# A fused adaLN, attention and sparse FFN kernel: the comparison that marks the chosen experts takes its second operand from PSUM, and the four engine orders change

## The edit

The function `highest` names four columns of PSUM beside the logits. For groups 0 to 2, `logits` writes each row's highest logit there with one more reduction, ahead of the one into `lmax`. `chosen` was a tensor_scalar of the marks in SBUF against a constant (not less than 3e38); it is now a tensor_tensor of the same marks against the row's highest logit in PSUM (greater than). All four orders differ. The diff, with the lines of the orders shown that the text below speaks of:

```diff
 TENSOR_PLAN = """
-i0 i2 i1 z0 z10 z1 n0 z2 z3 q0 z6 z4 p0 a0 a1 a2 a3 p2 n1 z7 b0 q1 p1 s0 s1 s2 a4 z5 a5 s3 a6 a7 w0 n2 a8 a9 w1
...
+i1 i2 i0 z0 z10 z1 n0 z2 z3 z6 q0 z4 z7 a0 a1 a2 a3 n1 p2 p1 p0 b0 q1 s0 s1 a4 a5 z5 s2 a6 s3 a7 n2 w0 a8 a9 w1
...
 SCALAR_PLAN = """
-z0 z1 j0 j1 z3 q0 z6 z4 z11 n1 a2 q1 e0 z9 z5 e1 e2 e3 c0 n2 z12 a3 z8 q2 e4 e5 n3 e6 e7 e8 e9 e10 q3 e11 e12
...
+z0 z1 j0 z3 j1 z11 z6 q0 z4 z9 n1 a2 q1 e0 z5 e1 e2 n2 e3 c0 z12 a3 q2 z8 e4 e5 n3 e6 e7 e8 e9 q3 e10 e11 e12
...
 VECTOR_PLAN = """
-j0 z0 j1 z1 a0 a1 g1 z3 u0 u1 z10 g2 v1 s0 s1 s2 s3 q0 n1 b0 g3 q1 s4 s5 z5 s6 s7 s8 s9 s10 s11 n2 b1 x0 q2 s12
-s13 s14 n3 s15 s16 i8 s17 i9 s18 s19 s20 i10 s21 s22 s23 s24 b2 i11 g4 s25 s26 s27 s28 s29 z6 x1 g5 s30 s31 s32
-i20 s33 i21 s34 s35 i22 i23 s36 s37 n4 s38 s39 q3 b3 m0 c0 x2 g6 n5 h0 m1 c1 h1 i36 i37 n6 h2 i38 i39 h3 m2 c2
-h4 h5 x3 g7 h6 h7 h8 h9 n7 h10 m3 c3 h11 f0 k12 k13 f1 k14 k15 f2 f3 f4
+j0 z0 j1 a0 z1 a1 g1 u0 z3 z10 u1 g2 v1 s0 s1 s2 s3 q0 n1 b0 g3 s4 s5 z5 s6 s7 q1 s8 s9 s10 s11 n2 b1 x0 s12 s13
+s14 q2 s15 s16 n3 s17 i8 s18 s19 i9 s20 s21 s22 i10 s23 i11 s24 b2 s25 z6 s26 s27 s28 s29 g4 x1 s30 s31 g5 s32
+s33 s34 i20 s35 s36 i21 i22 s37 n4 s38 s39 q3 b3 i23 m0 c0 h0 x2 g6 n5 h1 m1 c1 h2 h3 n6 i36 m2 i37 i38 c2 h4
+i39 h5 x3 g7 h6 h7 h8 h9 n7 h10 m3 c3 h11 k12 k13 f0 f1 k14 k15 f2 f3 f4
 """
 GPSIMD_PLAN = """
-z7 z0 z4 z8 j0 j1 z1 p1 p2 z6 u0 l0 l1 l2 p3 u1 l4 l5 l6 l7 l8 z11 l9 l10 z10 u2 l12 l13 l14 l15 l16 p4 l17 l18
...
+z0 z4 z8 j0 j1 p1 z1 z7 p2 z6 u0 l0 l1 l2 p3 u1 u2 l4 l5 l6 z10 l7 l8 l9 l10 z11 l12 l13 l14 l15 l16 l17 p4 l18
...
@@ -345,6 +345,9 @@
 
         def result_bank(n):
             return (ctx_bank, score_bank[2], ctx_bank, score_bank[2], score_bank[0])[n]
+
+        def highest(g):
+            return sums_bank(g)[:, GW // 2 + GT * NBLK:GW // 2 + GT * NBLK + GT]
 
         def sums_bank(g):
             return norm_bank if g < NG - 1 else score_bank[0]
@@ -775,6 +778,8 @@
                     dve.wait_ge(keys_made, 1)
                 logit = sums_bank(g)[:, GW // 2:GW // 2 + GT * NBLK].rearrange("p (i e) -> p i e", i=GT)
                 step(nc.vector.tensor_reduce(logit, sums.rearrange("p i s e -> p i e s"), AX.X, ALU.add))
+                if g not in shut_by_tensor:
+                    nc.vector.tensor_reduce(highest(g), logit, AX.X, ALU.max)
                 step(nc.vector.tensor_reduce(lmax[:], logit, AX.X, ALU.max))
                 most = lmax[:].rearrange("p (i o) -> p i o", o=1).broadcast_to([P, GT, NBLK])
                 nc.vector.scalar_tensor_tensor(out=keys[:, :, 0:NBLK], in0=most, scalar=UNDER, in1=logit, op0=ALU.add,
@@ -794,7 +799,8 @@
                 if g >= 1:
                     dve.wait_ge(chosen_turned, g)
                 each = marked[:, :, 0:NBLK].rearrange("p i (e o) -> p i e o", o=1).broadcast_to([P, GT, NBLK, PER])
-                nc.vector.tensor_scalar(chosen[:], each, FURTHEST, None, ALU.is_ge).then_inc(chosen_s, 1)
+                nc.vector.tensor_tensor(chosen[:], each, highest(g).rearrange("p (i e o) -> p i e o", e=1, o=1).broadcast_to(
+                    [P, GT, NBLK, PER]), ALU.is_gt).then_inc(chosen_s, 1)
 
             def hidden(n):
                 g = n // NH
```

More of the change, by code:

```diff
@@ L49 @@
-w33 r2 h3 w34 w35 w36 w37 d0 w38 w39 h4 h5 d1 o3 m2 d2 d3 h6 h7 d4 d5 h8 h9 d6 n7 d7 h10 r3 y0 d8 h11 h12 m3 y1
-h13 v12 v13 d9 d10 d11 h14 v14 h15 v15 d12 d13 y2 d14 d15 d16 d17 d18 d19 y3 y4
+i1 i2 i0 z0 z10 z1 n0 z2 z3 z6 q0 z4 z7 a0 a1 a2 a3 n1 p2 p1 p0 b0 q1 s0 s1 a4 a5 z5 s2 a6 s3 a7 n2 w0 a8 a9 w1
+w2 w3 a10 a11 p4 z9 p6 z8 b1 q2 o0 n3 s4 a12 p5 a13 s5 s6 a14 s7 a15 a16 w4 s8 a17 w5 a18 s9 a19 q3 a20 s10 a21
+w6 a22 s11 a23 w7 a24 w8 b2 w9 w10 a25 s12 s13 a26 a27 w11 s14 s15 a28 a29 w12 s16 o1 s17 s18 a30 s19 a31 s20
@@ L51 @@
+w13 a32 a33 w14 w15 a34 w16 a35 s21 a36 n4 s22 a37 w17 a38 w18 a39 s23 w19 w20 b3 w21 r0 w22 s24 w23 s25 h0 s26
+s27 s28 m0 w24 w25 o2 s29 n5 s30 s31 h1 s32 r1 w26 s33 s34 w27 h2 w28 h3 m1 s35 w29 n6 s36 s37 w30 r2 w31 s38
+w32 w33 w34 h4 w35 w36 s39 m2 w37 w38 w39 h5 d0 o3 d1 d2 d3 h6 h7 d4 d5 h8 h9 d6 n7 d7 h10 r3 d8 h11 d9 h12 m3
+y0 h13 v12 y1 v13 d10 d11 h14 v14 h15 v15 d12 d13 y2 d14 d15 d16 d17 d18 d19 y3 y4
 """
 SCALAR_PLAN = """
-z0 z1 j0 j1 z3 q0 z6 z4 z11 n1 a2 q1 e0 z9 z5 e1 e2 e3 c0 n2 z12 a3 z8 q2 e4 e5 n3 e6 e7 e8 e9 e10 q3 e11 e12
@@ L54 @@
-e13 e14 c1 e15 e16 z7 e17 e18 a4 e19 e20 e21 n4 e22 e23 a5 e24 e25 c2 e26 m0 e27 e28 n5 e29 e30 h0 a6 e31 e32 m1
-e33 n6 e34 e35 e36 h1 e37 h2 e38 h3 e39 c3 h4 h5 m2 y0 h6 h7 a7 h8 n7 h9 h10 y1 m3 h11 h12 h13 y2 h14 h15 y3 y4
+z0 z1 j0 z3 j1 z11 z6 q0 z4 z9 n1 a2 q1 e0 z5 e1 e2 n2 e3 c0 z12 a3 q2 z8 e4 e5 n3 e6 e7 e8 e9 q3 e10 e11 e12
+e13 c1 e14 e15 e16 e17 e18 e19 a4 e20 z7 n4 e21 a5 e22 e23 e24 e25 c2 e26 m0 e27 e28 e29 n5 e30 e31 h0 h1 e32 a6
+e33 m1 e34 n6 e35 e36 h2 e37 e38 h3 e39 m2 c3 h4 h5 y0 h6 h7 a7 h8 n7 y1 h9 h10 m3 h11 h12 h13 y2 h14 h15 y3 y4
@@ L62 @@
+s14 q2 s15 s16 n3 s17 i8 s18 s19 i9 s20 s21 s22 i10 s23 i11 s24 b2 s25 z6 s26 s27 s28 s29 g4 x1 s30 s31 g5 s32
+s33 s34 i20 s35 s36 i21 i22 s37 n4 s38 s39 q3 b3 i23 m0 c0 h0 x2 g6 n5 h1 m1 c1 h2 h3 n6 i36 m2 i37 i38 c2 h4
+i39 h5 x3 g7 h6 h7 h8 h9 n7 h10 m3 c3 h11 k12 k13 f0 f1 k14 k15 f2 f3 f4
 """
 GPSIMD_PLAN = """
-z7 z0 z4 z8 j0 j1 z1 p1 p2 z6 u0 l0 l1 l2 p3 u1 l4 l5 l6 l7 l8 z11 l9 l10 z10 u2 l12 l13 l14 l15 l16 p4 l17 l18
-l19 l20 l21 p5 l22 z9 l24 l25 l26 l27 l28 p6 l29 l30 k0 l31 l32 l33 l34 l35 k1 u3 l36 l37 l38 k2 k3 k4 k5 p7 k6
+z0 z4 z8 j0 j1 p1 z1 z7 p2 z6 u0 l0 l1 l2 p3 u1 u2 l4 l5 l6 z10 l7 l8 l9 l10 z11 l12 l13 l14 l15 l16 l17 p4 l18
@@ L66 @@
+l19 p5 l20 l21 l22 z9 u3 l24 l25 l26 l27 l28 l29 p6 l30 k0 l31 l32 k1 l33 l34 l35 k2 l36 l37 l38 k3 k4 k5 p7 k6
 k7 k8 k9 k10 k11
```

## The computation

```python
mod = (silu(c) @ wmod).reshape(...)           # six vectors: sa, ca, ga, sb, cb, gb
h = layernorm(x) * (1 + ca) + sa
x = x + ga * attention(h)                     # causal, one head of 128, all 2048 tokens
h = layernorm(x) * (1 + cb) + sb
# FFN on h
prob = softmax(h @ w_router + b_router)       # 2048 x 16
_, idx = top_k(prob, 4)
mask = (idx[:, :, None] == arange(16)).any(axis=1)
hid = relu(einsum('nd,ebd->neb', h, w1b) + b1b)
y = einsum('neb,ebd,ne->nd', hid, w2b, mask) + b2
x = x + gb * y
```

## The kernel as it stood

| what | value |
|---|---|
| time, median of 3 runs | 120.59 us (120.54 to 122.88) |
| the profiled execution | 120.65 us, span 118.9 us |
| TensorE matmul (PE) busy | 109.7 us, 92% of the span |
| VectorE (DVE) busy | 90.6 us, 76% |
| GpSimd (POOL) busy | 88.3 us, 74% |
| ScalarE (ACT) busy | 74.5 us, 63% |
| granted TensorE clock, mean | 1.00 |
| chain that ended last | PE 55%, POOL 19%, DVE 15%, issue 5%, ACT 3% |

### One profiled run, no edit

One profiled execution on the slowest core, in us unless ns is written; L12 is line 12 of the kernel. 1 busy time (PEld: TensorE's weight loads), 2 busy tenths in 40 slices (PEclk: granted clock), 3 DMA queues, 4 the chain that ended last, 5 costly groups with the idle time before them and its releaser, 6 DMA issues.

```text
span 118.9 us, 1980 instructions
## 1 busy us (share of the span) xinstructions
PE 109.7 (92%) x579; PEld 87.0 (73%) x579; DVE 90.6 (76%) x319; ACT 74.5 (63%) x158; POOL 88.3 (74%) x114
## 2 busy tenths in 40 slices
PE   5789999999998999979987999699998999999980
PEld 2467889788886888668775877588786878857770
DVE  5989999999999979759996969413599856856431
ACT  2244495799940898596567979788333578545430
POOL 6856799828999699999939689989995888932000
PEclk9999999999999999999999999999999999999999
DMA  2993000000000000000000000000000000011322
GB/s 50 269 348 88 3 0 6 0 0 0 0 6 0 6 0 0 0 3 0 0 0 0 6 0 0 0 0 0 0 0 0 6 6 0 0 37 52 88 88 88
DMA packets 5862, 3.41 MB, mean 29 GB/s; under 512 B 727, under 2 KB 5467, under 8 KB 5852
## 3 DMA queue, kind: packets, MB, share of 16 engines
q1 hardware_dynamic: 5420, 3.09, 8.7%
q10 hardware_dynamic: 432, 0.20, 0.7%
HBM read 2.24 MB, written 1.05 MB: 28 GB/s over the span
## 4 chain that ended last, share of the span: by engine, by line
PE 55%; POOL 19%; DVE 15%; issue 5%; ACT 3%; POOLq 0%; DVEq 0%; ACTq 0%
PE bank L883 10%; PE bank L887 9%; PE bank L884 9%; POOL p_lo L490 8%; PE bank L943 5%; PE bank L995 4%; PE bank L917 3%; POOL hid_lo L496 3%; PE bank L982 3%; DVE g_lo L734 3%; PE bank L983 3%; PE bank L1027 2%; DVE chosen L797 2%; DVE swung_sums L770 2%; PE bank L1115 2%
## 5 line engine op out<-in xcount | busy, mean ns | idle before, releaser
L490 POOL TENSOR_TENSOR p_lo<-p_full,p_hi 128x512 fp32r<-128x512 f32 (+2 forms) x36 | 43.6, 1234 | 7.7 <-ACT p_full L595 7.5
L588 ACT ACTIVATE p_hi<-bank 128x512 fp32r<-128x512 f32 (+2 forms) x36 | 20.7, 574 | 3.7 <-DVE bank L745 1.7
L595 ACT ACTIVATE p_full<-bank 128x512 f32<-128x512 f32 (+2 forms) x36 | 20.7, 575 | 2.3 <-POOL p_lo L490 2.2
L496 POOL TENSOR_TENSOR hid_lo<-hid_full,hid_hi 128x512 fp32r<-128x512 f32 x12 | 15.3, 1288 | 4.6 <-ACT hid_hi L622 4.6
L716 DVE TENSOR_REDUCE cmax<-bank 128x1 f32<-128x512 f32 x24 | 15.8, 683 | 1.8 <-PE bank L943 1.6
L995 PE MATMUL bank<-g_lo,zt_hi 128*128 128x512 f32 (+3 forms) x40 | 14.7, 374 | 1.0 <-DVE g_lo L734 1.0
L982 PE MATMUL bank<-g_hi,zt_hi 128*128 128x512 f32 (+3 forms) x40 | 15.1, 379 | 0.0
L983 PE MATMUL bank<-g_hi,zt_lo 128*128 128x512 f32 (+3 forms) x40 | 14.6, 364 | 0.0
L883 PE MATMUL bank<-p_hi,z_hi 128*128 128x512 f32 (+2 forms) x36 | 13.9, 386 | 0.0
L884 PE MATMUL bank<-p_hi,z_lo 128*128 128x512 f32 (+2 forms) x36 | 13.5, 374 | 0.0
L887 PE MATMUL bank<-p_lo,z_hi 128*128 128x512 f32 (+2 forms) x36 | 13.4, 373 | 0.0
(11 more groups left out here) (201 smaller groups left out, 258.0 us busy)
## 6 DMA issues: line engine op xcount, KB each, us to landing
x<-in_L_attn_y_all_dram SPq DMA_DIRECT2D x3, 256.0 KB, 3.2
out_dram<-res SPq DMA_DIRECT2D x3, 256.0 KB, 2.3
w<-in_L_ffn_w_dram SPq DMA_DIRECT2D x2, 256.0 KB, 4.0
x<-in_L_attn_y_all_dram SPq DMA_DIRECT2D x2, 128.0 KB, 2.9
wmod<-in_L_wmod_dram SPq DMA_DIRECT2D x1, 256.0 KB, 3.6
out_dram<-res SPq DMA_DIRECT2D x2, 128.0 KB, 1.8
wmod<-in_L_wmod_dram ACTq DMA_DIRECT2D x1, 128.0 KB, 2.6
wq<-in_L_attn_Wq_dram ACTq DMA_DIRECT2D x1, 64.0 KB, 2.9
```

Of the source, the lines that this page charges most:

```text
L490: pool.tensor_tensor(p_lo[:, s, w:], p_full[:, n % 2, w:], p_hi[:, s, w:].bitcast(F32), ALU.subtract).then_inc(p_lo_pool, 1)
L496: pool.tensor_tensor(hid_lo[:, m, :], hid_full[:, n % 2, :], hid_hi[:, m, :].bitcast(F32), ALU.subtract).then_inc(hid_lo_pool, 1)
L588: nc.scalar.activation(p_hi[:, s, w:], src, ACT.Exp).then_inc(p_hi_s, 1)
L595: nc.scalar.activation(p_full[:, n % 2, w:], src, ACT.Exp).then_inc(p_full_s, 1)
```

## Measured

Change in run time: -3.5%.

The changed kernel takes 117.36 us (median of 4 runs, 115.99 to 119.86) against 120.62 us; the ratio is 0.9649, with a 95% interval of 0.9576 to 0.9721. It is faster by 3.5%, where 119.6 us was forecast.

What follows compares the result with a forecast made beforehand. The prediction took TensorE to bound the kernel, its matmuls busy 92% of the span. It summed 120.6 - 0.8 (shorter comparison) - 0.2 (start) = 119.6 us, with a range of 118.3 to 121.0 us.

Steps and rivals of the forecast that it cites:

- What the comparison costs: VectorE's comparison on 512 columns: with an operand in PSUM it falls from 1445 ns to about 690 ns, 0.75 us less.
- its added reduction: The additional reduction that goes with the comparison: costs about 0.22 us, judged by its twin.
- a hold by GpSimd: At the old comparison: GpSimd, at work on SBUF, holds it; an operand in PSUM frees it of that.
- What the shorter comparison is worth: TensorE's waits for chosen: about 0.53 us less per group, two groups on the path, about 1.0 us, 0.8 us kept.
- The start: Before the first layer norm: GpSimd loses the "future" mask build from its order's head; up to 0.35 us, counted 0.2 us.
- For the rest of the new orders I have no row, and count nothing: The new orders apart from GpSimd's change at the start: no profile row for them, counted as no gain.
- The other side: Strongest case against: comparison keeps 1.4 us, two added reductions lengthen the path 0.45 us, new orders add a 0.5 us wait; 121.5 us.

## Afterwards

### Why the prediction was wrong

The forecast was 119.6 us, the measured time 117.36 us. The direction was right, the size was not.

- **What the comparison costs: right.** It was forecast to fall from 1445 to about 690 ns once it reads PSUM, and measured 688 ns; its added reduction was put at 0.22 us and measured 0.233 us. The reason given, a hold by GpSimd, is shown too: with the new orders alone the old comparison of group 1 took 0.43 us when it started 0.12 us before the end of a GpSimd operation, against 1.47 us when it started at the beginning of one.
- **What the shorter comparison is worth: too small in the old orders, and the wrong account for the change.** The forecast took 0.8 us off, for waits of TensorE in two of the three groups where the comparison is made, and expected little of the third. With the comparison changed alone the kernel took 119.07 us, ratio 0.9827 (0.9770 to 0.9883), and TensorE's work from its transposes of w2 to those of the first half of the last result (the stretch, below) was 1.63 us shorter. By the starts of TensorE's matmuls the first two groups gave 0.87 us, near the forecast, but the third counted as well: its shorter comparison took away a stall of 0.51 us in the output projection. On top of the new orders the same edit brought no measurable time: ratio 0.9635 without it, 0.9628 with it.
- **The start, 0.2 us for GpSimd's shorter way to the first layer norm: of the right sign, its size not settled.** The first step of that norm's rstd came 0.29 us earlier. TensorE reached its transposes of w2 0.1 us earlier in the execution shown, but that point lay anywhere between 22.67 and 25.86 us in five profiles that have this start.
- **The step that failed: "For the rest of the new orders I have no row, and count nothing".** What was put at nothing is the main cause of the measured outcome. With the four new orders alone, and the old comparison, the kernel took 116.71 us, ratio 0.9635 (0.9553 to 0.9717): the whole gain. They took away six stalls of TensorE, 4.55 us by the starts of its matmuls, and the stretch got 4.52 us shorter. The profile of the kernel before had lines for it: waits of TensorE for the shift copies (1.0 us), the norm (0.6 us) and hid_full (0.3 us) besides those for chosen (1.6 us), each of which an order can take away. And these lines list too little: the six stalls show 3.58 us as idle time, while the starts of the matmuls show 4.55 us.
- **How much of that still is the comparison: about a quarter.** The new orders also moved the old comparison to places where GpSimd held it for less time, so that it took 655 ns in the mean with no edit to it. With the whole change and the comparison done twice, 1.4 us in all, the stretch was 3.47 us shorter than in the kernel before, not 4.71. So about 3.5 us are the orders' with a comparison as long as before, and about 1.2 us hang on a short one, which the orders bring by themselves.
- **The other side, 121.5 us by a comparison that stays at 1.4 us and a new wait, did not occur.** Even with the comparison done twice the new orders kept a ratio of 0.9743 (0.9672 to 0.9813).

How the orders do it is shown in part. The gain adds up by place: with only the first half of all four orders new the stretch was 2.38 us shorter, with only the second half 1.90 us. Some of TensorE's steps moved alone do not bring it. Moving five of its waiting steps behind ready work, with nothing else changed, left the time as it was (ratio 1.0018), since 2.4 us of waits came back at neighbouring steps. Putting work behind chosen's transposes as well brought 1.1 us (ratio 0.9910). With norm 4's transposes moved too and one exponential moved in ScalarE's order, with GpSimd's order as before, the stretch was longer again by 0.9 us. The full 4.5 us were seen only with the orders of all four engines changed together. TensorE's new order with the other three left as they were was not run, nor any other engine's new order alone; which is the smallest set of moves that gives the gain stays open.

### What to carry to other kernels

A new order of the steps is a change of its own: list all waits of the bounding engine, price them by the distance between the starts of its instructions and not by the listed idle time, and ask of each whether the new order leaves enough ready work ahead of it and behind it. When one waiting step is moved, follow its chain to the next return to the bounding engine and to the engines that feed it, or the wait only changes its place. A gain from a shorter operation and one from a better order can be the same microseconds: here they were 1.63 and 4.52 us each alone, and 4.71 us together. So they must not be added without a look at whether the order already shortens the operation.

### What the runs showed of the hardware

The same instruction of VectorE, a 512-column comparison with its input in SBUF, took between 0.43 and 1.59 us in these profiles. In all 21 cases, in seven kernels, it ended 0.28 to 0.32 us after the end of a GpSimd operation that was running when it started or that began within 0.02 us of its start. The form with one operand in PSUM took 0.69 us at each of its 15 places: faster than the held form, and slower than a form that was held for about 0.1 us (0.43 us). The mean duration of such a group describes the neighbours of the operation rather than the operation.
